# A two-pass graph kernel: where x is staged and which queues load it, when W is turned, and how many load places and row sets the second pass has

### What is the reference?

```python
def _L0(x, adj, h):                      # N = 8192, F = 128, all fp32
    return 0.9 * (adj @ x) + 0.1 * h
def _L1(X, A, W, b):
    A_hat = A + eye(N)
    d = A_hat.sum(axis=1) ** (-0.5)
    return (d[:, None] * A_hat * d[None, :]) @ X @ W.T + b
x = layernorm(x + _L0(x, adj, h))
x = layernorm(x + _L1(x, adj, W, b))
```

### What does the change do?

x: all eight groups (4 MB) get a place of their own, `x_stage`, where groups 0 to 3 of u will lie later; SP and ACT each load half of every group; all x loads are issued in the prologue, those of groups 4 to 7 behind the third load of `adj`. The load of W stands behind those of `adj` 2, and W is turned in slot 8, its copy in slot 9, not ahead of the first step. Group 1 is shifted, rounded and lowered in the slots -3, -2 and -1. The row 15 of the first pass takes the u groups in the order 1, 2, 3, 4, 0, 5, 6, and once x's groups 1 to 4 are done with, two places (not one) open in their room. The second pass has six row sets (not four), four of them in x's groups 5 and 6, and takes its rows in another order. Number of loads, steps, matmuls and bytes stay as they were.

```diff
+SECOND_ROWS = (0, 12, 1, 13, 2, 14, 3, 15, 4, 10, 5, 11, 6, 8, 7, 9)
...
-        row = i // 2 if i % 2 == 0 else rows - 1 - i // 2
...
+        both = iter(range(known) if row < rows - 1 else (1, 2, 3, 4, 0, 5, 6))
...
-    EARLY_LOADS, LATE_LOADS = 9 * GROUPS, BLOCKS * GROUPS - 1
-    LATE_FREE = SPL * (BLOCKS * GROUPS - 4)
...
+    EARLY, LATE, ALL_PLACES = PLACES, PLACES + 1, PLACES + 3
+    EARLY_GROUP, LATE_GROUP, WHOLE_GROUP = 5, 1, 4
+    LAST_X = max(k for k, load in enumerate(LOADS) if load.with_x and LATE_GROUP <= load.group < LATE_GROUP + 4)
+    LATE_FREE = SPL * LAST_X + SPL
...
+    for f in FETCHES:
+        early = LOADS[f.first].job.kind == "first" and LOADS[f.first].row < 2 * EARLY_GROUP - 1
+        usable = [*range(PLACES), *range(EARLY, LATE * early), *range(LATE, ALL_PLACES * (f.first > LAST_X))]
+        f.user, f.place = min((last_user[place], place) for place in usable)
...
+    SHIFT_X, RAISE_X, LOWER_X = ([max(SPL * g + at, SPL + at + 2) for g in range(GROUPS)] for at in (-9, -8, -7))
+    TURN_W, TAKE_W = 8, 9
...
-    SETS2 = 4
+    SETS2, LATE_SETS, FETCH_FIRST = 6, 4, 6
+    LATE_ROW = max(SECOND_ROWS[:LATE_SETS])
...
-        late_rows = nc.alloc_sbuf_tensor_at("late_rows", [P, 4, ROWS], fp32, offset=x_at + 3 * GROUP_BYTES)
...
+        x_stage = nc.alloc_sbuf_tensor_at("x_stage", [P, GROUPS, TILES, F], fp32, offset=u_at)
+        late_rows = nc.alloc_sbuf_tensor_at("late_rows", [P, 2 * LATE_SETS, ROWS], fp32, offset=x_at + (LATE_GROUP + 4) * GROUP_BYTES)
...
         def x_raw(g):
-            at = g % 2 * 2
-            return rowbuf[:, at:at + 2, :].rearrange("p s (t f) -> p (s t) f", f=F)
+            return x_stage[:, g, :, :]
+
+        def load_x(eng, g, quadrants):
+            for q in quadrants:
+                eng.dma_start(x_raw(g)[q * Q:(q + 1) * Q, :, :], x_d[g, q]).then_inc(x_loaded[g], 16)
...
@@ sync
-            def load_x(g):
-                if g >= 2:
-                    sp.wait_ge(xl_ready, g - 1)
-                    sp.wait_ge(xw_ready, g - 1)
...
             def fetch_second(j):
-                if j < SETS2:
+                if j < LATE_SETS:
+                    sp.wait_ge(multiplied, PASS_STEPS)
+                    sp.wait_ge(part_stored, 16 * (LATE_ROW + 1))
+                    sp.wait_ge(resid_stored, 16 * (LATE_ROW + 1))
+                elif j < SETS2:
...
-            load_x(0)
-            load_quadrants(sp, 0, SP_QUADRANTS)
+            load_x(sp, 0, SP_QUADRANTS)
+            load_quadrants(sp, FETCHES[0], SP_QUADRANTS)
+            load_x(sp, 1, SP_QUADRANTS)
+            load_quadrants(sp, FETCHES[1], SP_QUADRANTS)
+            load_x(sp, 2, SP_QUADRANTS)
+            load_x(sp, 3, SP_QUADRANTS)
+            load_quadrants(sp, FETCHES[2], SP_QUADRANTS)
             sp.dma_start(w_raw[:, :], W[:, :]).then_inc(w_loaded, 16)
-            load_x(1)
-            load_quadrants(sp, 1, SP_QUADRANTS)
+            for g in range(4, GROUPS):
+                load_x(sp, g, SP_QUADRANTS)
...
@@ tensor
             def row_work(t):
+                if t == TURN_W:
+                    pe.wait_ge(w_loaded, 16)
+                    nc.tensor.transpose(aux[:, 0:F], w_raw[:, :], ident[:, :]).then_inc(w_turned, 1)
...
             pe.wait_ge(consts_ready, 3)
-            pe.wait_ge(w_loaded, 16)
-            nc.tensor.transpose(aux[:, 0:F], w_raw[:, :], ident[:, :]).then_inc(w_turned, 1)
-            pe.wait_ge(w_ready, 1)
...
@@ scalar
+            load_x(act, 0, ACT_QUADRANTS)
+            load_quadrants(act, FETCHES[0], ACT_QUADRANTS)
+            load_x(act, 1, ACT_QUADRANTS)
+            load_quadrants(act, FETCHES[1], ACT_QUADRANTS)
             act.wait_ge(consts_ready, 3)
-            load_quadrants(act, 0, ACT_QUADRANTS)
             nc.scalar.activation(std[:, 0, :], ident[:, 0:R], ACT.Sqrt)
-            load_quadrants(act, 1, ACT_QUADRANTS)
-            act.wait_ge(w_turned, 1)
-            nc.scalar.activation(w_t[:, :], aux[:, 0:F], ACT.Copy).then_inc(w_ready, 1)
-            load_quadrants(act, 2, ACT_QUADRANTS)
+            load_x(act, 2, ACT_QUADRANTS)
+            load_x(act, 3, ACT_QUADRANTS)
+            load_quadrants(act, FETCHES[2], ACT_QUADRANTS)
+            for g in range(4, GROUPS):
+                load_x(act, g, ACT_QUADRANTS)
             raise_x(0)
-            raise_x(1)
```

More of the change, by code:

```diff
@@ L4, with __init__ @@
 from itertools import accumulate
+class Job:
+    def __init__(self, kind, number, row):
+        self.kind, self.number, self.row = kind, number, row
+        self.begin = self.end = self.first_u = None
 class Load:
-    def __init__(self, row, group, with_x, with_u):
-        self.row, self.group = row, group
+    def __init__(self, job, group, with_x, with_u):
+        self.job, self.row, self.group = job, job.row, group
         self.with_x, self.with_u = with_x, with_u
[L17 to L25, removed]
@@ L28, in plan, with __init__, fetch @@
-def plan(rows, groups, steps_a_load):
-    loads, first, second = [], [], []
+class Fetch:
+    def __init__(self, first):
+        self.first = first
+        self.place = self.user = self.use = self.issue_at = None
+SECOND_ROWS = (0, 12, 1, 13, 2, 14, 3, 15, 4, 10, 5, 11, 6, 8, 7, 9)
+def plan(rows, groups, steps_a_load):
+    loads, first, second, fetches = [], [], [], []
+    left = {row: list(range(row // 2, groups)) for row in range(rows)}
+    def fetch(load):
+        fetches.append(Fetch(len(loads)))
+        at = len(loads) * steps_a_load
+        job = load.job
+        job.begin = at if job.begin is None else job.begin
+        job.first_u = at if job.first_u is None and load.with_u else job.first_u
+        job.end = at + steps_a_load - 1
+        loads.append(load)
@@ L30, in plan @@
     for row in range(rows):
         known = row // 2
+        job = Job("first", row, row)
+        first.append(job)
         late = {-(-(i + 1) * groups // known) - 1: i for i in range(known)}
         alone = iter(range(known, groups))
[L34 to L37, removed]
-        row = i // 2 if i % 2 == 0 else rows - 1 - i // 2
-        mine = [Load(row, group, False, True) for group in range(row // 2, groups)]
-        second.append(Job(row, mine, len(loads), steps_a_load))
-        loads += mine
@@ L42, in plan @@
-    return loads, first, second
+        both = iter(range(known) if row < rows - 1 else (1, 2, 3, 4, 0, 5, 6))
+        for at in range(groups):
+            fetch(Load(job, next(both) if at in late else next(alone), True, at in late))
+    for number, row in enumerate(SECOND_ROWS):
+        job = Job("second", number, row)
+        second.append(job)
+        for group in left[row]:
+            fetch(Load(job, group, False, True))
+    return loads, first, second, fetches
 def graph_resnorm_kernel(nc, x, adj, h, W, b, out):
@@ L66, in graph_resnorm_kernel @@
     SPL = TILES // PAIR
-    SLOTS = 3
+    PLACES = 3
     HIS, LOS = 4, 3
@@ L73, in graph_resnorm_kernel @@
     HQ = P // 2
-    LOADS, FIRST, SECOND = plan(BLOCKS, GROUPS, SPL)
+    LOADS, FIRST, SECOND, FETCHES = plan(BLOCKS, GROUPS, SPL)
     STEPS = len(LOADS) * SPL
@@ L85, in direct @@
         load = LOADS[s // SPL]
-        return s % SPL == 0 and not (load.with_x and load.with_u) and (load.row < DIRECT_ROWS or not load.with_x)
+        alone = load.job.kind == "second" or load.with_x and not load.with_u and load.row < DIRECT_ROWS
+        return s % SPL == 0 and alone
     SPLIT = [s for s in range(STEPS) if not direct(s)]
@@ L113, in graph_resnorm_kernel @@
     LAST_DIRECT = max(s for s in range(PASS_STEPS) if direct(s))
-    EARLY, LATE = SLOTS, SLOTS + 1
-    EARLY_LOADS, LATE_LOADS = 9 * GROUPS, BLOCKS * GROUPS - 1
-    LATE_FREE = SPL * (BLOCKS * GROUPS - 4)
[L119 to L129, removed]
+    EARLY, LATE, ALL_PLACES = PLACES, PLACES + 1, PLACES + 3
+    EARLY_GROUP, LATE_GROUP, WHOLE_GROUP = 5, 1, 4
+    LAST_X = max(k for k, load in enumerate(LOADS) if load.with_x and LATE_GROUP <= load.group < LATE_GROUP + 4)
+    LATE_FREE = SPL * LAST_X + SPL
+    last_user = {place: -1 for place in range(LATE)}
+    last_user.update({place: LAST_X for place in range(LATE, ALL_PLACES)})
+    uses = [0] * ALL_PLACES
+    issued = -1
+    for f in FETCHES:
+        early = LOADS[f.first].job.kind == "first" and LOADS[f.first].row < 2 * EARLY_GROUP - 1
+        usable = [*range(PLACES), *range(EARLY, LATE * early), *range(LATE, ALL_PLACES * (f.first > LAST_X))]
+        f.user, f.place = min((last_user[place], place) for place in usable)
+        f.use = uses[f.place]
+        uses[f.place] += 1
+        issued = f.issue_at = max(SPL * f.user + SPL - 1 if f.user >= 0 else -1, issued)
+        last_user[f.place] = f.first
+    LAST_EARLY = max(k for k, f in enumerate(FETCHES) if f.place == EARLY)
+    FETCHED_FIRST = 3
     TAKE, BACK, MIX_IN, ROOT, STATS, DEVIATION, INVERT, SCALES, SCALED, NORMAL = 1, 2, 3, 4, 4, 5, 6, 7, 8, 9
@@ L171, in graph_resnorm_kernel @@
         us = sb("us", [P, KEPT, 2, TILES, F], f32r)
```

(126 more changed lines are left out.)

8 lines of the change are left out of this document (3 added, 5 removed).

### What did one profiled run look like?

One profiled execution on the slowest core, in us unless ns is written; L12 is line 12 of the kernel. 1 busy time (PEld: TensorE's weight loads), 2 busy tenths in 40 slices (PEclk: granted clock), 3 DMA queues, 4 the chain that ended last, 5 costly groups with the idle time before them and its releaser, 6 DMA issues.

```text
span 1674.3 us, 19279 instructions
## 1 busy us (share of the span) xinstructions
PE 1550.0 (93%) x6361; PEld 1146.8 (68%) x6361; DVE 1217.4 (73%) x1393; ACT 836.9 (50%) x1007; POOL 1269.0 (76%) x659
## 2 busy tenths in 40 slices
PE   1798999999999999999999999999998898897887
PEld 1465776777777777888888888887655565565554
DVE  3887787777676676676666655757788789687686
ACT  2464565455455455555545454535354455354454
POOL 3997888788777777677767665768787788686776
PEclk8998999999999999999999999999999999999999
DMA  9999999999999879899777877799999999999995
GB/s 246 282 312 310 316 327 309 296 299 304 260 283 265 251 205 256 227 245 260 216 228 224 246 212 199 224 255 287 307 321 311 313 320 323 292 318 288 284 296 139
DMA packets 466051, 454.40 MB, mean 271 GB/s; under 512 B 15136, under 2 KB 457760, under 8 KB 465952
## 3 DMA queue, kind: packets, MB, share of 16 engines
q1 hardware_dynamic: 254752, 243.44, 53.5%
q10 hardware_dynamic: 211200, 209.74, 43.6%
HBM read 440.53 MB, written 12.58 MB: 271 GB/s over the span
## 4 chain that ended last, share of the span: by engine, by line
PE 63%; DMA 12%; POOL 11%; issue 6%; DVE 3%; ACT 2%; SPq 2%; ACTq 1%; POOLq 0%; DVEq 0%
PE acc_x L537 13%; PE acc_x L530 12%; PE acc_x L531 12%; POOL a_lo L440 10%; DMA chunk<-in_adj_dram 7%; PE acc_x L546 6%; PE acc_u L537 6%; PE acc_u L530 6%; PE acc_u L531 6%; DMA chunk_late<-in_adj_dram 2%; ACT a_hi L666 1%; DVE chunk L793 1%; PE aux L618 1%; ACTq L289 1%; PE acc_u L609 1%
## 5 line engine op out<-in xcount | busy, mean ns | idle before, releaser
L440 POOL TENSOR_TENSOR a_lo<-chunk,a_hi 128x1024 fp32r<-128x1024 f32 x411 | 982.4, 2411 | 307.0 <-PE acc_u L537 151.2
L793 DVE STREAM_TRANSPOSE chunk<-chunk 128x1024 f32<-128x1024 f32 x517 | 616.7, 1216 | 76.3 <-DMA chunk<-in_adj_dram 76.2
L666 ACT ACTIVATE a_hi<-chunk 128x1024 fp32r<-128x1024 f32 x411 | 435.1, 1060 | 441.9 <-DVE chunk L793 204.0
L530 PE MATMUL acc_x<-a_hi,xs 128*128 128x512 f32 x1000 | 423.4, 423 | 4.3 <-ACT a_hi L666 4.2
L798 DVE TENSOR_TENSOR a_lo<-a_ps,a_hi 128x1024 fp32r<-128x1024 f32 x169 | 206.1, 1220 | 292.2 <-PE acc_u L537 176.2
L531 PE MATMUL acc_x<-a_hi,xs 128*128 128x512 f32 x1000 | 392.4, 392 | 0.0
L537 PE MATMUL acc_x<-a_lo,xs 128*128 128x512 f32 x1000 | 361.0, 406 | 30.0 <-POOL a_lo L440 27.2
L666 ACT ACTIVATE a_hi<-a_ps 128x1024 fp32r<-128x1024 f32 x169 | 173.1, 1024 | 155.0 <-PE acc_u L537 69.6
L537 PEld LDWEIGHTS acc_x<-a_lo,xs 128*128 128x128 f32 x1000 | 183.6, 189 | 86.8 <-POOL a_lo L440 45.7
L530 PEld LDWEIGHTS acc_x<-a_hi,xs 128*128 128x128 f32 x1000 | 189.2, 189 | 62.0 <-issue 15.8
L531 PEld LDWEIGHTS acc_x<-a_hi,xs 128*128 128x128 f32 x1000 | 189.1, 189 | 56.0 <-issue 18.0
(11 more groups left out here) (79 smaller groups left out, 1323.6 us busy)
## 6 DMA issues: line engine op xcount, KB each, us to landing
chunk<-in_adj_dram ACTq DMA_DIRECT2D x326, 512.0 KB, 9.0
chunk<-in_adj_dram SPq DMA_DIRECT2D x326, 512.0 KB, 8.8
chunk_late<-in_adj_dram ACTq DMA_DIRECT2D x38, 512.0 KB, 11.1
chunk_late<-in_adj_dram SPq DMA_DIRECT2D x38, 512.0 KB, 11.2
chunk_early<-in_adj_dram ACTq DMA_DIRECT2D x36, 512.0 KB, 8.8
chunk_early<-in_adj_dram SPq DMA_DIRECT2D x36, 512.0 KB, 9.2
rowbuf<-in_x_dram SPq DMA_DIRECT2D x32, 128.0 KB, 6.5
rowbuf<-in_L_gnn_h_dram SPq DMA_DIRECT2D x16, 256.0 KB, 9.1
```

What stands on the lines that cost most here:

```text
L440: nc.gpsimd.tensor_tensor(in_bands(lo_tiles(s)), by_tile(a_view(s)), in_bands(hi_tiles(s)).bitcast(fp32), ALU.subtract).then_inc(lo_pool, 1)
L530: nc.tensor.matmul(bank[:, :], high[:, tile + t, :], moving, start=first and t == 0, stop=False)
L666: nc.scalar.activation(in_bands(hi_tiles(s)), source, ACT.Copy).then_inc(hi_ready, 1)
L793: nc.vector.transpose(a_view(s), a_view(s)).then_inc(turned, 1)
```

### How long did it take before?

| | |
|---|---|
| time, median of 3 runs | 1693.76 us (1667.61 to 1696.99) |
| profiled execution | 1676.13 us, its span 1674.3 us |
| busy: PE, DVE, ACT, POOL | 1550.0, 1217.4, 836.9, 1269.0 us |
| DMA | 454.40 MB, mean 271 GB/s |
| first matmul instruction's wait (`aux`, W turned, for the load of W) | 17.2 us |

### What happened to the run time?

The edit cost 2.4% of the run time.

| | before | after |
|---|---|---|
| time, median | 1684.28 us (4 runs) | 1716.34 us (4 runs, 1704.45 to 1725.0) |
| ratio | 1 | 1.0245, 95% interval 1.0192 to 1.0298 |
| span of the profiled execution | 1674.3 us | 1720.6 us |
| DMA | 454.40 MB, mean 271 GB/s | 454.40 MB, mean 264 GB/s |

The account below looks back on a forecast made before the run. Loads of adj were taken to bound both ends, TensorE the middle. Gains of 6.5 (place), 1 (row sets, order) and 6 us (start), 13 us in sum, from a middle of about 1681 gave 1668 us, range 1652 to 1686.

Parts of the forecast that it names:

- One more place makes the second pass one load shorter: Just ahead of the second pass: one more load lands while PE is the bound, taking 6.5 us off the end.
- a load costs 6.6 us whatever the engines do: Second pass, bound by loads of adj: 2.1 MB a load, 6.6 us each, with the DMA engines at 327 GB/s.
- The bytes bind until 1650 us, and the tail stays.: End of the run: bytes are the bound until 1650 us, and the 25 us of tail behind them stay.
- The row sets and the order of rows take off 1 us.: Second pass: they move no bytes and take off only waits that lie beside the DMA bound, 1 us.
- The start brings 6 us: First 100 us: fewer bytes moved than 325 GB/s would give, worth 15 us, of which 6 us were taken as gain.
- The way to a slower end: Row 0 and second pass: x ahead of adj's fourth load starves steps, later row fetch delays SP's queue; two loads late, 1707 us.

### Why was the prediction wrong?

It forecast 1668 us and a gain of 13 us. The kernel took 1716 us, 2.4% more than before.

**The main cause: a fifth place for loads, while one of the two DMA queues carried all row traffic.** In the second pass SP's queue carries its half of every load of adj and all row traffic (12.6 MB in 48 transfers), ACT's only its half of the loads. SP's halves go to partitions 0 to 63, ACT's to 64 to 127. In the trace both queues together move 348 GB/s, SP's alone 203. With one extra place ACT does not get ahead: SP stood ready and waited 198 us in all for ACT's issues. With two it waited 5 us, and its half of a load landed 15.5 us behind ACT's in the second half of the pass. The rate from 1400 to 1650 us was 256 GB/s and not 297, and that stretch alone explains 35 of the 46 us between the two profiled runs.

What shows it is this. The fifth place by itself, added to a kernel with the new start and the old rows and row sets, took the time from 1682 to 1721 us (1.0028 and 1.0272 of the kernel before); with the new rows and sets, from 1696 to 1716 us (1.0133 and 1.0245). With the fifth place kept and the 16 stores of the results moved from SP to ACT, the kernel took 1662 us, and SP's half no longer landed later than ACT's (-1.8 us). The same move took the kernel before from 1684 to 1655 us. So with the stores on ACT the change costs 1.0% (0.9862 beside 0.9768) in place of 2.4%; these two have intervals of 0.5 and 1.0% either way, so that the cost has shrunk is only just clear of the noise. Of 200 single microseconds from 1400 to 1600 us, each queue carried at least 40% of the bytes in 143 before, in 53 with the change, and in 158 with the stores moved.

Step by step:

- *One more place makes the second pass one load shorter, 6.5 us.* This is the step that failed. It took the rate of the second pass as given ("a load costs 6.6 us whatever the engines do"), and took it from the fastest 50 us of the pass (327 GB/s); in the kernel before a load took 7.3 us in the first half of the pass and 7.56 in the second. The load did come earlier (293 GB/s at 1125 to 1150 us, where it was 251), but the place changed the rate at which all later ones came: 8.60 us a load in the second half of the pass and not 7.56. Nor was a gain of the place found once the queues were even: with the stores on ACT the change takes 0.9862 of the time before, and the kernel before itself takes 0.9768.
- *The bytes bind until 1650 us, and the tail stays.* Right as far as it goes. The first turn of the last load came 21.0 us ahead of the end in both kernels.
- *The row sets and the order of rows take off 1 us.* With them and one extra place the kernel took 1696 us, with the old ones and otherwise the same 1682 us. Each ratio has an interval of about one per cent, so a cost of about 1% is likely, not sharply measured, and which of the two it is was not tried. With two extra places they cost nothing that can be measured (1716 us with them, 1721 without).
- *The start brings 6 us, as W no longer holds it up and SP's queue is evened out.* It brought nothing: 1.0028, with the new start alone. The wait of PE for W (17.2 us) became one for the first turned load (34.0 us). ACT, which now issues half of x, stood in its own DMA issues until 30.36 us, and rounds the first group of x only then, though this had been ready since 6.8 us. That the start costs hardly a microsecond all the same fits POOL, which is full in row 0 in both kernels (59.6 of the 60 us from 40 us on): the first load of the next row was turned at 92.8 us and not at 91.4.
- *The way to a slower end: the 4 MB of x starve row 0, and a later row fetch holds SP back, two loads late, 1707 us.* The size was near, and one of its words was right, that SP's queue would be held back. But it named the wrong place and a one-time delay; row 0 was not starved, and the loss builds up over the 36 loads of the second half of the pass.

What bore on this was in the trace of the kernel before: the two queues' shares of 61.1% and 49.2% in the second pass, and a rate that fell to 288 and 284 GB/s in late slices of the page at full share. The forecast used the queues' shares of the first 80 us only. The 2.3% that the stores' move brings to the kernel before was there to be found.

Open is how the imbalance slows the packets. The even microseconds had become slower too, 283 GB/s and not 312 from 1400 to 1600 us. As many of them as before, each kind at the slow kernel's own rate (283 even, 244 uneven), would give 272 GB/s, where it had 254 and the kernel before 296. By this estimate their number explains less than half of the fall, and the rest has no cause that a run shows. The length of the lag is not the measure of the loss either: with ACT's issues tied to SP's it fell by half by the packets (from 10.7 to 5.1 us), and a load still took 8.87 us; and the kernel before, at 0.7 us, still gained 2.3% from the move of the stores. Whether the even bytes, or something else about stores on SP's queue, brought those gains was not tried apart: no run moved the row fetches in place of the stores.

### What carries over to other kernels?

When two queues each fill their own part of the partitions, as here, the loads had the rate of the pair (348 GB/s, not 203) only while both were at work: count all bytes of each queue, stores and small fetches too, and even them out before adding a buffer, which may otherwise only let one queue run ahead of the other. DMA issues ahead of an engine's first work are time of that engine, most of all when the queue behind it is full.

### What did the runs show of the hardware that was not expected?

- The busy share of the DMA engines says nothing of their rate: it was 1.10 at 348, 1.11 at 297, 1.12 at 256 and 1.13 at 203 GB/s. The mean time of a 1,024 byte packet is the better row: from 1400 to 1650 us it was 62 and 58 ns (SP, ACT) before, 73 and 70 ns after.
- Two queues that mostly write to the same 32 partitions at a time reached 233 GB/s where two on different quadrants reached 295 (200 to 500 us), and the kernel took 1990 us, in one run with smaller issues.
- From 1500 to 1650 us an issue of a load took ACT 0.42 us in the mean, and SP, whose sequencer was then issuing all the time, 3.41 us.
- 4.2 MB of stores, under 1% of all bytes, moved from one queue to the other, were worth 2.3% and 3.7% (0.9768, and 0.9862 against 1.0245).
